# First attention of a two-layer block: weighted sums in slot pairs, the exponential per head, the maxima over two bank pairs, the first shift rows by DMA

## What was changed

Four parts, all in the first attention:

- PV of two slots goes out together, behind the scores of slots 1, 3, 5, 7, 9 and 11; the other work of TensorE moves to other slots.
- The exponential is one instruction for each head, and the scores of a head wait for that head's exponential of the slot before.
- The maxima alternate between banks 2-3 and 6-7 from run 3 on, and a run waits for the one before the last; the projections of q and k for all units but the first stay in banks 2 and 3.
- The negated maxima of the first 512 queries are made by ScalarE (8x128) and put into one row for each head by two DMAs, instead of two multiplications by VectorE over 8x512; the other seven rows are zero from the start. VectorE's order is set anew.

```diff
-        MAX_BANK = (2, 2, 2, 2, 2, 2, 6, 2, 6, 6)
+        MAX_BANK = (2, 2, 2, 6, 2, 6, 2, 6, 2, 6)
...
+        def qk_bank(n, i):
+            return (2, 3, 7, 6)[i] if n == 0 else (2, 3, 2, 3)[i]
...
-                    pe.wait_ge(s_mx, NR * (n - 1) + 8)
+                    pe.wait_ge(s_mx, NR * (n - 1) + 9)
...
+            elif i == 2:
+                pe.wait_ge(s_mx, NR * n + 3)
...
             else:
-                pe.wait_ge(s_mx, NR * n + r)
-                if r == 3:
-                    pe.wait_ge(s_hi0, 4 * n + 3)
+                pe.wait_ge(s_mx, NR * n + r - 1)
...
             for h in range(2):
+                if not (first and j == 0):
+                    pe.wait_ge(s_exp, 2 * (12 * u + j - 1) + h + 1)
                 pe.matmul(banks[:, h, 0:wd], ka[:, w, h, k], qa[:, w, h, q], start=True, stop=False)
-                mm = pe.matmul(banks[:, h, 0:wd], kb[0:KB_ROWS, w, h, k], qb[0:KB_ROWS, w, h, q], start=False, stop=True)
-            mm.then_inc(s_st, 1)
+                pe.matmul(banks[:, h, 0:wd], kb[0:KB_ROWS, w, h, k], qb[0:KB_ROWS, w, h, q], start=False, stop=True)\
+                  .then_inc(s_st, 1)
...
                 if j == 0:
                     max_pe(pe, u, w, 7)
+                    v_pe(pe, u, w, bu, 1)
                     max_pe(pe, u, w, 8)
-                    v_pe(pe, u, w, bu, 1)
                 elif j == 1:
+                    if not first:
+                        pv_pe(pe, u - 1, x_, 10, first)
+                        pv_pe(pe, u - 1, x_, 11, first)
                     max_pe(pe, u, w, 9)
                     if not last:
                         qk_pe(pe, n, x_, bn, 0, False)
                         qk_pe(pe, n, x_, bn, 1, False)
-                elif j == 2:
                     turn_pe(pe, u, 1, first)
...
+                elif j == 9:
+                    pv_pe(pe, u, w, 6, first)
+                    pv_pe(pe, u, w, 7, first)
+                    if not last:
+                        max_pe(pe, n, x_, 3)
+                        turn_pe(pe, n, 0, False)
                 elif j == 10 and not last:
-                    turn_pe(pe, n, 0, False)
                     max_pe(pe, n, x_, 4)
-                elif j == 11 and not last:
-                    max_pe(pe, n, x_, 5)
-                    max_pe(pe, n, x_, 6)
-                    v_pe(pe, n, x_, bn, 0)
+                elif j == 11:
+                    if not last:
+                        max_pe(pe, n, x_, 5)
+                    pv_pe(pe, u, w, 8, first)
+                    pv_pe(pe, u, w, 9, first)
+                    if not last:
+                        v_pe(pe, n, x_, bn, 0)
+                        max_pe(pe, n, x_, 6)
...
-            act.activation(pr[:, j % NRING, :, 0:wd], banks[:, 0:2, 0:wd], ACT.Exp, scale=SCALE0).then_inc(s_exp, 1)
+            for h in range(2):
+                act.wait_ge(s_st, 2 * (12 * u + j) + h + 1)
+                act.activation(pr[:, j % NRING, h, 0:wd], banks[:, h, 0:wd], ACT.Exp, scale=SCALE0).then_inc(s_exp, 1)
...
+        def mneg_act(act, n):
+            act.wait_ge(s_turn, 2 * n + 1)
+            if n > 0:
+                act.wait_ge(s_row, 32 * n)
+            act.activation(mneg[:, :], banks[0:2 * NCH, 4, 0:P], ACT.Copy, scale=-1.0).then_inc(s_neg, 1)
...
                 elif j == 9 and not last:
+                    lo_dve(dve, n, x_, 3)
                     max_dve(dve, n, 3, False)
-                    lo_dve(dve, n, x_, 3)
                 elif j == 10 and not last:
-                    mrow_dve(dve, n, x_, 0)
                     max_dve(dve, n, 4, False)
...
+                sp.wait_ge(s_neg, n + 1)
+                for h in range(2):
+                    sp.dma_start(qb[DH:DH + 1, w, h, 0:BLK].bitcast(F32), mneg[h * NCH:(h + 1) * NCH, :].bitcast(F32)).then_inc(s_row, 16)
```

More of the change, by code:

```diff
@@ L100, in build_kernel @@
         mD = sb("mD", [MROWS, 2, NCH, P])
+        mneg = sb("mneg", [2 * NCH, P], F32R)
         msk = sb("msk", [P, BLK])
@@ L208, in build_kernel @@
         s_kp, s_mx, s_turn, s_mrow = (sem(n) for n in ("max_scored", "max_taken", "max_turned", "max_rows"))
+        s_neg, s_row = sem("max_negated"), sem("max_row_in")
         s_st, s_exp, s_msk, s_padd, s_pv = (sem(n) for n in ("scored", "exp_done", "prob_masked", "prob_added", "pv_done"))
@@ L310, in qk_pe @@
                 if not first:
-                    pe.wait_ge(s_mx, NR * (n - 1) + 8)
+                    pe.wait_ge(s_mx, NR * (n - 1) + 9)
             elif i == 2 and first:
                 pe.wait_ge(s_cbe, 5)
[L314 to L320, removed]
+            elif i == 2:
+                pe.wait_ge(s_mx, NR * n + 3)
+            pe.matmul(banks[:, qk_bank(n, i), :], wqkv[:, w, isk * D:(isk + 1) * D],
+                      xT[:, b * SEQ + half * BLK:b * SEQ + (half + 1) * BLK], start=True, stop=True).then_inc(s_qk, 1)
         def max_pe(pe, n, w, r):
@@ L324, in max_pe @@
                 pe.wait_ge(s_lo0, 4 * n + 2)
-            elif r == 8:
-                pe.wait_ge(s_mx, NR * n + 7)
-            elif r == 6:
+            elif r < 3:
+                pe.wait_ge(s_mx, NR * n + r)
+            elif r == 3 and n == 0:
+                pe.wait_ge(s_lo0, 4)
+            elif r == 3:
+                pe.wait_ge(s_hi0, 4 * n + 3)
+                pe.wait_ge(s_nw, 2 * (n - 1) + 1)
+                if n > 1:
+                    pe.wait_ge(s_xacc, n - 1)
+            elif r == 4 and n == 0:
+                pe.wait_ge(s_mx, 3)
+            elif r == 4:
                 pe.wait_ge(s_lo0, 4 * n + 4)
             else:
-                pe.wait_ge(s_mx, NR * n + r)
-                if r == 3:
-                    pe.wait_ge(s_hi0, 4 * n + 3)
+                pe.wait_ge(s_mx, NR * n + r - 1)
             for s, c, at in MAX_RUNS[r]:
@@ L351, in v_pe @@
             if k == 0:
-                pe.wait_ge(s_mrow, 2 * n + 1)
+                pe.wait_ge(s_neg, n + 1)
             else:
@@ L362, in scores_pe @@
             if j == 0:
-                pe.wait_ge(s_mrow, 2 * u + 1)
+                pe.wait_ge(s_row, 32 * (u + 1))
                 pe.wait_ge(s_lo0, 4 * u + 2)
@@ L367, in scores_pe @@
             elif j == 4:
-                pe.wait_ge(s_mrow, 2 * u + 2)
+                pe.wait_ge(s_mrow, u + 1)
                 pe.wait_ge(s_lo0, 4 * u + 4)
@@ L371, in scores_pe @@
                 pe.wait_ge(s_dup[3], 16 * 2 * (u + 1))
-            if not (first and j == 0):
-                pe.wait_ge(s_exp, 12 * u + j)
             q, k = slice(sbk * BLK + o, (sbk + 1) * BLK), slice(t * P, (t + 1) * P)
             for h in range(2):
+                if not (first and j == 0):
+                    pe.wait_ge(s_exp, 2 * (12 * u + j - 1) + h + 1)
                 pe.matmul(banks[:, h, 0:wd], ka[:, w, h, k], qa[:, w, h, q], start=True, stop=False)
-                mm = pe.matmul(banks[:, h, 0:wd], kb[0:KB_ROWS, w, h, k], qb[0:KB_ROWS, w, h, q], start=False, stop=True)
-            mm.then_inc(s_st, 1)
+                pe.matmul(banks[:, h, 0:wd], kb[0:KB_ROWS, w, h, k], qb[0:KB_ROWS, w, h, q], start=False, stop=True)\
+                  .then_inc(s_st, 1)
         def pv_pe(pe, u, w, j, first):
@@ L382, in pv_pe @@
             if masked(j) is None:
-                pe.wait_ge(s_exp, 12 * u + j + 1)
+                pe.wait_ge(s_exp, 2 * (12 * u + j + 1))
             else:
@@ L408, in out_pe @@
             if not last:
-                pe.wait_ge(s_mrow, 2 * u + 4)
+                pe.wait_ge(s_mrow, u + 2)
             for i in range(TB):
@@ L444, in unit0_pe @@
                         qk_pe(pe, n, x_, bn, 1, False)
-                elif j == 2:
                     turn_pe(pe, u, 1, first)
[L447 to L453, removed]
-                    sums_pe(pe, u - 1, 1, False)
[L455 to L459, removed]
+                elif j == 2 and not first:
+                    sums_pe(pe, u - 1, 1, False)
+                elif j == 3:
+                    pv_pe(pe, u, w, 0, first)
+                    pv_pe(pe, u, w, 1, first)
+                    if first:
+                        router_const_pe(pe, 0)
+                elif j == 4:
+                    if first:
+                        router_const_pe(pe, 1)
+                    if not last:
+                        max_pe(pe, n, x_, 0)
+                elif j == 5:
+                    pv_pe(pe, u, w, 2, first)
+                    pv_pe(pe, u, w, 3, first)
+                    if not first:
+                        out_pe(pe, u - 1, False)
@@ L460, in unit0_pe @@
                     if not last:
                         max_pe(pe, n, x_, 1)
+                elif j == 6:
                     sums_pe(pe, u, 0, first)
-                elif j == 7 and not last:
-                    max_pe(pe, n, x_, 2)
-                    qk_pe(pe, n, x_, bn, 2, False)
+                    if not last:
+                        max_pe(pe, n, x_, 2)
+                elif j == 7:
+                    pv_pe(pe, u, w, 4, first)
```

(64 more changed lines are left out.)

## The program it belongs to

```python
q = jnp.einsum('bse,hde->bhsd', x, Wq) + bq[None, :, None, :]
k = jnp.einsum('bse,hde->bhsd', x, Wk) + bk[None, :, None, :]
v = jnp.einsum('bse,hde->bhsd', x, Wv) + bv[None, :, None, :]
scores = jnp.einsum('bhsd,bhtd->bhst', q, k) / scale
scores = jnp.where(causal[None, None], -jnp.inf, scores)
att = jax.nn.softmax(scores, axis=-1) / scale
z = jnp.einsum('bhst,bhtd->bhsd', att, v)
return z.reshape(b, s, h * dh) @ proj
```

## Baseline

| | |
|---|---|
| median of 3 runs | 1214.39 us |
| profiled execution: own time, span | 1211.56 us, 1209.7 us |
| busy over the span: TensorE, VectorE, ScalarE, GpSimd | 90%, 65%, 58%, 45% |
| granted TensorE clock, mean | 0.953 |
| stretch 300 to 500 us: TensorE busy, of 200 us | 188.28 us, clock 0.97 |
| the same: VectorE, ScalarE, GpSimd busy | 147.50, 97.90, 116.87 us |
| chain that ended last: TensorE, VectorE, ScalarE | 56%, 28%, 3% |

### Its profile

The page is one execution under the profiler, slowest core; times in us unless marked ns, Lnnn a source line. Parts: engine busy times, 40 slices in busy tenths (PEclk is TensorE's granted clock), DMA queues, the critical chain, the costliest instruction groups (busy, mean ns, idle before and its releaser), DMA issues.

```text
span 1209.7 us, 16770 instructions
## 1 busy us (share of the span) xinstructions
PE 1088.0 (90%) x5839; PEld 580.4 (48%) x5839; DVE 790.0 (65%) x1579; ACT 704.2 (58%) x965; POOL 539.5 (45%) x445
## 2 busy tenths in 40 slices
PE   3799999999999999999985779999999769999998
PEld 2444455454554444545444522222322247878876
DVE  6777777777778677786735532223322169999998
ACT  3354554545545445454442369998999647566664
POOL 1365655656556565556670000000000035878876
PEclk9799999999999999999997689999999969999999
DMA  4111111111111111110200000000000001221210
GB/s 121 24 35 26 42 31 35 42 25 36 34 33 42 25 36 34 32 42 19 45 35 1 1 3 11 12 11 12 12 12 10 9 0 53 90 71 52 87 52 35
DMA packets 35032, 40.22 MB, mean 33 GB/s; under 512 B 19524, under 2 KB 22228, under 8 KB 33932
## 3 DMA queue, kind: packets, MB, share of 16 engines
q1 hardware_dynamic: 34956, 39.23, 12.6%
HBM read 19.23 MB, written 1.11 MB: 17 GB/s over the span
## 4 chain that ended last, share of the span: by engine, by line
PE 56%; DVE 28%; issue 9%; ACT 3%; SPq 1%; POOL 1%; DMA 1%; DVEq 0%; ACTq 0%
PE banks L969 9%; PE banks L391 8%; PE banks L957 6%; DVE mxa L561 5%; PE banks L319 5%; PE banks L376 5%; DVE qb L1274 5%; PE banks L336 4%; PE banks L377 4%; PE banks L412 3%; PE banks L357 3%; PE banks L402 2%; DVE kb L546 2%; DVE zz L596 2%; DVE qb L575 2%
## 5 line engine op out<-in xcount | busy, mean ns | idle before, releaser
L679 POOL TENSOR_TENSOR pacc<-pacc,prob 128x1024 f32<-128x1024 f32 (+3 forms) x160 | 274.0, 1712 | 72.7 <-ACT prob L485 63.4
L485 ACT ACTIVATE prob<-banks 128x1024 f32<-128x1024 f32 x192 | 155.8, 811 | 192.6 <-PE banks L377 157.3
L978 ACT ACTIVATE prob<-banks 128x1024 f32<-128x1024 f32 x256 | 238.7, 1094 | 22.6 <-PE banks L957 22.6
L1307 POOL TENSOR_TENSOR ka<-prob,qb 128x512 fp32r<-128x512 f32 x108 | 165.2, 1551 | 60.0 <-ACT qb L1257 33.2
L391 PE MATMUL banks<-prob,v 128*64 128x512 f32 (+3 forms) x768 | 167.0, 513 | 1.6 <-POOL prob L670 1.6
L376 PE MATMUL banks<-qa,ka 128*128 128x512 f32 (+3 forms) x384 | 158.0, 419 | 5.2 <-ACT prob L485 3.9
L969 PE MATMUL banks<-prob,v 128*32 128x512 f32 x1024 | 137.1, 608 | 0.8 <-DVE pacc L986 0.3
L1263 ACT ACTIVATE prob<-banks,w 128x512 f32<-128x512 f32 x144 | 94.6, 687 | 70.8 <-PE banks L1225 70.7
L670 POOL TENSOR_SCALAR_AFFINE_SELECT prob<-prob 128x256 f32<-128x256 f32 x128 | 52.1, 407 | 179.0 <-ACT prob L485 178.9
L377 PE MATMUL banks<-qb,kb 72*128 72x512 f32 (+3 forms) x384 | 131.3, 350 | 0.0
L923 POOL TENSOR_TENSOR sq<-sq 64x512 f32<-64x512 f32 x8 | 8.3, 1034 | 259.7 <-DVE sq L919 259.7
(11 more groups left out here) (209 smaller groups left out, 1635.1 us busy)
## 6 DMA issues: line engine op xcount, KB each, us to landing
qb<-qa SPq DMA_DIRECT2D x64, 128.0 KB, 2.3
ka<-ka SPq DMA_DIRECT2D x64, 128.0 KB, 2.3
prob<-gate_rows SPq DMA_DIRECT2D x8, 1024.0 KB, 4.6
w<-in_experts SPq DMA_DIRECT2D x9, 514.0 KB, 3.5
wqkv<-in_wqkv SPq DMA_DIRECT2D x16, 193.0 KB, 2.4
x<-in_x SPq DMA_DIRECT2D x4, 256.0 KB, 4.0
zz<-pacc SPq DMA_DIRECT2D x64, 16.0 KB
wpr<-pacc SPq DMA_DIRECT2D x64, 16.0 KB
```

The source lines that it names most:

```text
L485: act.activation(pr[:, j % NRING, :, 0:wd], banks[:, 0:2, 0:wd], ACT.Exp, scale=SCALE0).then_inc(s_exp, 1)
L679: pool.tensor_tensor(pacc[:, sbk, :, o:BLK], pacc[:, sbk, :, o:BLK], pr[:, j % NRING, :, 0:wd], ALU.add).then_inc(s_padd, 1)
L978: act.activation(prob[:, n % NP1, :], banks[:, 2 * (n % 3):2 * (n % 3) + 2, :].rearrange("p b c -> p (b c)"), ACT.Exp, scale=2 * SCALE1).t ...
L1307: pool.tensor_tensor(act2[1][:, tb % 2, i, :], hid[:, tb % 2, i, :], act2[0][:, tb % 2, i, :], ALU.subtract).then_inc(s_hlP, 1)
```

## Timing with the edit

Run time went down by 2.5%.

The changed kernel takes 1184.09 us, the median of 4 runs (1183.85 to 1191.01), against 1215.84 us before (median of 4, 1212.97 to 1219.31). The ratio is 0.9751, with a 95% interval of 0.9706 to 0.9797: faster by 2.5%.

What follows compares the result with a forecast made beforehand. TensorE was taken as the bound of the first attention, busy 188.28 of 200 us. 1214 less 18 (maxima), 9 (pairs) and 2 (exponential) gave 1185 us; the prediction was 1186 us, range 1168 to 1207.

Steps and rivals of the forecast that it cites:

- Maxima: First attention, two bank pairs: three quarters of TensorE's 24.0 us of waits for VectorE's reductions taken back, 18 us less.
- 38.14 us as the length of any unit: First attention: one unit takes 38.14 us between same logarithms of two units, with TensorE idle about 2.2 us in each.
- Pairs of weighted sums: First attention, TensorE: paired 64-column blocks save 0.15 us for each of six pairs, 14 us over 16 units, counted as 9.
- Exponential per head: First attention: the split removes most of TensorE's 3.2 us of waits for exponentials, counted as 2 us less.
- a way to the other side: Slots 4, 8, 10: TensorE waits for slower ScalarE, about 2.5 us a unit, 1222 us; slower by over 0.3% given 0.09.
- 2 us a unit for the split: ScalarE: two exponentials of 598 ns instead of one of 1024 ns cost about 2 us a unit, nothing on the path.
- Rows by DMA: First attention: the rows have some 6 us before the next unit's scores and should cost nothing.
- VectorE's relief from these multiplications: First attention: VectorE loses two row multiplications on the reductions' path, part of the maxima's 18 us.

## Looking back

### Why the time came out near the prediction and three of its terms did not

**The main cause is the overlap of scoring and reducing the maxima over two bank pairs.** While VectorE reduces one block of scores in one pair of banks, TensorE writes the next block into the other pair. With that part and its order alone, and the other three parts undone, the kernel took 1187.68 us, against 1216.04 us before and 1184.09 us with the whole change. With the overlap alone taken away, by letting a block of maxima wait for the one just before it, the changed kernel took 1230.59 us. TensorE's waits for the first reductions were 24.0 us in 24 waits over the stage before; after, two single waits for maxima are left, of 5.6 and 1.6 us. What the new order of the engines is worth by itself stays open: no kernel had the two bank pairs in the old order, and the rest of the change without the overlap is slower than the kernel before (1230.59 against 1216.47 us).

**Maxima, forecast as 18 us: right in kind, too small.** The prediction took back three quarters of the 24.0 us of waits for reductions and stopped there. With the maxima over two bank pairs alone the idle time of TensorE in a unit (two heads of one batch, 16 of them in the stage) went from 2.14 to 0.60 us, about 20 us over 13 units, and the time fell by 28 us (1216.04 to 1187.68). Two things were mis-sized: none of the waits stayed in the units, and the clock was left out. Before, a wait of 1.48 us for a reduction stood at the same place in every unit, and behind it in every second unit the granted clock was 0.61 and 0.53 in two stretches of 2 us, which is the lower of its levels, 1.2 of 2.4 GHz, for most of both: eight matmuls took 2.07 instead of 1.16 us, and the unit 38.14 instead of 36.94 us. Six such units are 7.2 us. The clock row in the page of before has 9 in nearly every slice and hides this; the lengths of two units side by side show it. The prediction took 38.14 us as the length of any unit, from two starts that happened to enclose a long one. In the changed kernel all 13 units are at a clock of 1.00 and within 35.23 to 35.29 us. Why the clock falls in one unit and not in the next, behind the same wait, is not shown.

The Trainium skill, in "TensorE: Matmul & The Clock Gate", under "A second HAM failure mode: psum-queue depth-cycling", tells of a bf16 kernel in which short idle gaps between groups of matmuls came so often that the clock swung between its two levels, with throughput lost to falling and recovering between the bursts. The trace of before agrees in that its clock falls and comes back in every second unit, at 1.20 us each time. That more idle gaps bring more of this is not borne out here: with pairs of weighted sums put into the kernel before, the idle time doubled and the clock stayed at 1.00.

**Pairs of weighted sums, forecast as 9 us: wrong.** The prediction read, from two blocks of the softmax sums with the same shape, that a block of 64 output columns costs 0.86 us behind another and 1.01 us alone, and counted the difference as time. There is a saving of busy time: pairs put into the kernel before lowered TensorE's from 34.80 to 33.60 us a unit, and pairs in the changed kernel from 34.57 to 34.2. Why it is 1.2 us in the one and 0.4 in the other is not shown. It is not on the path: the kernel before with pairs took 1221.71 us against 1216.47, since TensorE's idle time rose from 2.14 to 4.33 us, most of it in waits for VectorE. The changed kernel with the sums sent singly again took 1184.86 us, the same as in pairs; there is 0.4 us more work in a unit, and the wait for exponentials (4.9 us over the units with pairs) is gone. The waits point to the reason: a block sent singly between two score blocks covers an exponential, and sent in pairs it leaves every other gap short.

**Exponential per head, forecast as 2 us: wrong in size, for a reason that the prediction had placed elsewhere.** It was priced by the waits of the kernel before, 3.2 us, where single sums hid it. With pairs and one exponential over both heads the kernel took 1192.36 us, 8 us more than with the split, and TensorE waited 26.7 us for exponentials. The prediction had named a way to the other side: TensorE waiting for ScalarE in the slots without a weighted sum, because the split makes ScalarE slower in sum. The wait was real, about 1.8 us a unit, but with the split turned about: the split is what keeps it away. Whether the split alone is worth anything beside single sums was not resolved: 1184.86 us with it, 1187.68 us without it and without the DMA rows, with ranges that overlap (units of 35.26 and 35.43 us in the two traces). ScalarE did not pay 2 us a unit for the split either, as the prediction estimated: two exponentials of 512 columns follow each other in 1.08 us against 1.02 for one of 1024, and its busy time in a unit went from 18.64 to 19.65 us, with the copy of the negated maxima in it; with that copy and without the split it was 18.91 us, so the split is 0.74 us of it.

**Rows by DMA, forecast as free: right, and worth nothing.** The changed kernel with the rows of negated maxima below q made by two multiplications on VectorE again, in place of a copy on ScalarE and two DMAs, took 1184.9 us. The prediction also counted VectorE's relief from these multiplications among the reasons why the waits for reductions would end; with two bank pairs, 1.38 us more on VectorE in each unit brought no wait back.

So the nearness of 1186 us to the measured 1184.09 is in part luck. The overlap was given 18 us and brought 28, the pairs were given 9 us and brought nothing, and the two errors nearly cancel.

What is left in a unit is a wait of 0.7 us for the normalized sums ahead of the output projection: the chain of work that ended last goes there in the changed kernel from the projection of q and k through ScalarE's bias and VectorE's rounding, rows, reciprocal and product, one behind the other.

```profile
298.51 0.68 ACT qa L521
...
299.92 0.74 DVE qa L583
...
301.46 1.28 DVE qb L612 x2
...
302.77 0.74 DVE kb L583
...
304.32 0.71 DVE banks L618
...
305.05 0.70 DVE yneg L620
...
307.08 0.44 DVE zz L632
...
307.56 2.21 PE banks L421 x32
```

These are pieces of that chain (start us, us, what). That it helps to hold the unit at 35.25 us is read from the trace; no run shortened it.

### What to carry to other kernels

When a busy engine waits for a short reduction between its blocks, give the blocks a second place to write before shaving its work; here the first, with the order that went with it, brought 28 us and the second nothing. Work saved on the busiest engine counts only where it was not hiding another engine's latency: price it by what the engine would wait for instead. Compare the lengths of successive rounds of a loop before one of them is taken as the length: a difference between equal rounds (36.94 and 38.14 us here) is a cost with a cause of its own.

### What the runs showed of the hardware that was not expected

- A wait of 1.48 us between stretches of work was followed in every second unit by a granted clock of 0.61 and 0.53 in two stretches of 2 us, and in the others by 1.00, with the same instructions in both.
- The amount of idle time does not tell whether the clock falls. With pairs put into the kernel before, units with 4.33 us of idle time in waits of at most 1.4 us kept a clock of 1.00. With the maxima one after the other, units with 2.7 us of it had 0.91 (40.06 - 37.38), 0.96 or 1.00 (37.11 - 34.41).
- Pairs of weighted sums, with their 64 output columns, lowered TensorE's busy time by 1.20 us a unit in the kernel before and by 0.4 us in the changed one.
- Two exponentials of 512 columns back to back took 1.08 us, though one alone is 0.60 us.
